# Normalisations and probability scaling as two-input VectorE instructions with a broadcast operand

### What is the reference?

```python
sim = einsum('ncs,nds->ncd', key, query) * KC ** (-0.5)      # KC = 128
sim = softmax(sim, axis=1)
context = einsum('ncd,nds->ncs', sim, value)
...
x = x + tanh(g_xattn[0]) * attention(ctx, ctx, layernorm(x))
x = x + tanh(g_ffn[0]) * ffn(layernorm(x), gate_w, up_w, down_w, fc1_w, fc2_w, expert_w, gamma, beta)
# ffn(h): layernorm(relu(h @ up_w)**2 @ down_w
#                   + ((h @ fc1_w) @ expert_w * sum of the two largest of h @ gate_w) @ fc2_w) * gamma + beta
```

### What was edited?

q is now only centred, not scaled: the factor 1/sqrt(variance + eps) goes into the scale of the exponential, together with 1/sqrt(128), which is why the variance is multiplied by 128 ahead of the root. The centring, the normalisation of h and the product of the probabilities with gate / sum read their factor as a second, broadcast input. The probabilities are no longer stored scaled; high part and remainder are both made from the unscaled ones, and the cast to the high part falls away. In the prologue VectorE's list is also reordered. The tile `weight` and the semaphore `weight_ready` are new, `probs_ready` is gone.

```diff
@@ -629,8 +630,9 @@
 
             def exponentials(n, b):
                 act.wait_ge(neg_max_ready, nth(n, b))
+                act.wait_ge(rstd_ready["x"], nth(n, b))
                 src = down_bank[b][:, 0:TOK] if is_first(n) else probs[:, b, :]
-                act.activation(probs[:, b, :], src, ACT.Exp, bias=neg_max[:, b, :], scale=SCALE,
+                act.activation(probs[:, b, :], src, ACT.Exp, bias=neg_max[:, b, :], scale=rstd["x"][:, b, :],
                                accum_out=exp_sum[:, b, :]).then_inc(exp_ready, 1)
 
             def hT_hi_part(n, b):
@@ -769,19 +771,24 @@
                 wait_apart(dve, stats_ready[k], nth(g, b))
                 dve.bn_aggr(moments[k][:, b, :], stats[k][:, b, :]).then_inc(moments_ready[k], 1)
                 dve.wait_ge(moments_ready[k], nth(g, b))
-                dve.tensor_scalar(rstd[k][:, b, :], moments[k][:, b, 1:2], EPS, None, ALU.add
-                                  ).then_inc(var_ready[k], 1)
+
+                if k == "x":
+                    dve.tensor_scalar(rstd[k][:, b, :], moments[k][:, b, 1:2], EPS, float(TOK), ALU.add, ALU.mult
+                                      ).then_inc(var_ready[k], 1)
+                else:
+                    dve.tensor_scalar(rstd[k][:, b, :], moments[k][:, b, 1:2], EPS, None, ALU.add
+                                      ).then_inc(var_ready[k], 1)
 
             def q_stats(n, b):
                 wait_apart(dve, x_loaded[b], 16 * (n + 1))
                 layernorm_stats("x", xs[:, PAIR * n + b, :], n, b)
 
             def make_q(n, b):
-                dve.wait_ge(rstd_ready["x"], nth(n, b))
+                dve.wait_ge(moments_ready["x"], nth(n, b))
                 if not is_first(n):
                     dve.wait_ge(hT_made, nth(n, b) - PAIR)
-                dve.tensor_scalar(normed[:, b, :], xs[:, PAIR * n + b, :], moments["x"][:, b, 0:1],
-                                  rstd["x"][:, b, :], ALU.subtract, ALU.mult).then_inc(q_ready, 1)
+                dve.tensor_tensor(normed[:, b, :], xs[:, PAIR * n + b, :],
+                                  moments["x"][:, b, 0:1].to_broadcast([P, HID]), ALU.subtract).then_inc(q_ready, 1)
 
             def ctxT_lo_part(n, b):
                 dve.wait_ge(ctxT_hi_ready, nth(n, b))
@@ -805,34 +812,32 @@
 
             def negate_max(n, b):
                 dve.wait_ge(row_max_ready, nth(n, b))
-                dve.tensor_scalar(neg_max[:, b, :], row_max[:, b, :], -SCALE, None, ALU.mult
+                dve.wait_ge(rstd_ready["x"], nth(n, b))
+                dve.tensor_scalar(neg_max[:, b, :], row_max[:, b, :], rstd["x"][:, b, :], -1.0, ALU.mult, ALU.mult
                                   ).then_inc(neg_max_ready, 1)
 
             def score_max(n, b):
                 rows_max(n, b)
                 negate_max(n, b)
 
-            def make_probs_hi(n, b):
+            def make_probs(n, b):
 
                 dve.wait_ge(exp_ready, nth(n, b))
                 dve.reciprocal(exp_inv[:, b, :], exp_sum[:, b, :]).then_inc(exp_inv_ready, 1)
                 dve.wait_ge(exp_inv_ready, nth(n, b))
                 if is_first(n):
                     dve.wait_ge(tanh_ready, 1)
-                dve.tensor_scalar(probs[:, b, :], probs[:, b, :], exp_inv[:, b, :], gates[:, 0:1],
-                                  ALU.mult, ALU.mult).then_inc(probs_ready, 1)
-                dve.wait_ge(probs_ready, nth(n, b))
+                dve.tensor_scalar(weight[:, b, :], exp_inv[:, b, :], gates[:, 0:1], None, ALU.mult
+                                  ).then_inc(weight_ready, 1)
+                dve.wait_ge(weight_ready, nth(n, b))
                 if not is_first(n):
                     dve.wait_ge(attended, nth(n, b) - PAIR)
-                dve.tensor_copy(probs_hi[:, b, :], probs[:, b, :]).then_inc(probs_hi_ready, 1)
-
-            def make_probs_lo(n, b):
+                dve.tensor_tensor(probs_hi[:, b, :], probs[:, b, :], weight[:, b, :].to_broadcast([P, TOK]), ALU.mult
+                                  ).then_inc(probs_hi_ready, 1)
                 dve.wait_ge(probs_hi_ready, nth(n, b))
-                rest(probs_lo[:, b, :], probs[:, b, :], probs_hi[:, b, :], probs_lo_ready)
-
-            def make_probs(n, b):
-                make_probs_hi(n, b)
-                make_probs_lo(n, b)
+                dve.scalar_tensor_tensor(out=probs_lo[:, b, :], in0=probs[:, b, :], scalar=weight[:, b, :],
+                                         in1=f32(probs_hi[:, b, :]), op0=ALU.mult, op1=ALU.subtract
+                                         ).then_inc(probs_lo_ready, 1)
 
             def add_attended(n, b):
                 at = xs[:, PAIR * n + b, :]
@@ -850,8 +855,10 @@
             def make_h(n, b):
                 dve.wait_ge(rstd_ready["x1"], nth(n, b))
                 dve.wait_ge(qT_made, nth(n, b))
-                dve.tensor_scalar(normed[:, b, :], xs[:, PAIR * n + b, :], moments["x1"][:, b, 0:1],
-                                  rstd["x1"][:, b, :], ALU.subtract, ALU.mult).then_inc(h_ready, 1)
+                dve.scalar_tensor_tensor(out=normed[:, b, :], in0=xs[:, PAIR * n + b, :],
+                                         scalar=moments["x1"][:, b, 0:1],
+                                         in1=rstd["x1"][:, b, :].to_broadcast([P, HID]),
+                                         op0=ALU.subtract, op1=ALU.mult).then_inc(h_ready, 1)
 
             def hT_lo_part(n, b):
                 dve.wait_ge(hT_hi_ready, nth(n, b))
@@ -955,18 +962,16 @@
             qT_lo_part(0, 1)
             score_max(0, 0)
             fc1T_lo_part(0)
-            make_probs_hi(0, 0)
-            rows_max(0, 1)
-            make_probs_lo(0, 0)
-            negate_max(0, 1)
+            make_probs(0, 0)
+            score_max(0, 1)
+            make_x1(0, 0)
+            make_probs(0, 1)
             fc1T_lo_part(1)
-            make_probs(0, 1)
-            make_x1(0, 0)
+            make_h(0, 0)
             latW_lo_part(0)
-            make_h(0, 0)
-            latW_lo_part(1)
             add_attended(0, 1)
             x1_stats(0, 1)
+            latW_lo_part(1)
             hT_lo_part(0, 0)
             make_h(0, 1)
             ctxT_lo_part(1, 0)
```

More of the change, by code:

```diff
@@ L134, in flamingo_block @@
         exp_inv = sb("exp_inv", [P, PAIR, 1])
+        weight = sb("weight", [P, PAIR, 1])
         row_max = sb("row_max", [P, PAIR, 1])
@@ L190, in flamingo_block @@
         exp_inv_ready = sem("exp_inv_ready")
-        probs_ready = sem("probs_ready")
+        weight_ready = sem("weight_ready")
         probs_hi_ready = sem("probs_hi_ready")
```

### What did one profiled run look like?

One profiled execution on the slowest core, in us unless ns is written; L12 is line 12 of the kernel. 1 busy time (PEld: TensorE's weight loads), 2 busy tenths in 40 slices (PEclk: granted clock), 3 DMA queues, 4 the chain that ended last, 5 costly groups with the idle time before them and its releaser, 6 DMA issues.

```text
span 168.8 us, 3007 instructions
## 1 busy us (share of the span) xinstructions
PE 154.0 (91%) x1044; PEld 140.7 (83%) x1044; DVE 116.8 (69%) x244; ACT 71.7 (43%) x126; POOL 60.0 (36%) x57
## 2 busy tenths in 40 slices
PE   7879564999999999999999999999999999999960
PEld 7667353999998879999988789999987899989950
DVE  1799899786638889885477997963779973123443
ACT  3567541979576020784530116747301145720100
POOL 1367439568864643333001442440005420000202
PEclk9999999999999999999999999999999999999998
DMA  5799991500041000244000001100000011000101
GB/s 177 222 361 327 333 364 34 181 0 4 0 137 51 0 4 24 88 140 124 0 2 0 0 0 62 62 0 0 0 0 4 0 62 62 4 0 0 62 0 62
DMA packets 8985, 12.46 MB, mean 74 GB/s; under 512 B 1424, under 2 KB 4496, under 8 KB 8976
## 3 DMA queue, kind: packets, MB, share of 16 engines
q1 hardware_dynamic: 8976, 12.34, 22.6%
HBM read 10.24 MB, written 2.10 MB: 73 GB/s over the span
## 4 chain that ended last, share of the span: by engine, by line
PE 64%; DVE 19%; issue 9%; POOL 4%; DMA 2%; POOLq 1%; DVEq 0%
PE up_bank L370 9%; PE up_bank L372 9%; PE up_bank L371 9%; DVE normed L853 6%; PE down_bank L370 5%; PE down_bank L372 5%; PE down_bank L371 5%; PE routed_banks L370 4%; PE routed_banks L372 4%; PE routed_banks L371 4%; DVE stats_x L768 3%; POOL rstd_x L1031 3%; PE ctx_bank L377 3%; PE down_bank L421 2%; DVE xs L840 2%
## 5 line engine op out<-in xcount | busy, mean ns | idle before, releaser
L370 PE MATMUL up_bank<-hT_hi,up_hi 128*128 128x256 f32 x128 | 36.8, 287 | 0.0
L372 PE MATMUL up_bank<-hT_hi,up_lo 128*128 128x256 f32 x128 | 36.2, 283 | 0.0
L371 PE MATMUL up_bank<-hT_lo,up_hi 128*128 128x256 f32 x128 | 36.2, 283 | 0.0
L1031 POOL TENSOR_TENSOR rstd_x<-rstd_x,neg_half 128x1 f32<-128x1 f32 x16 | 8.8, 551 | 52.7 <-DVE rstd_x L772 52.6
L370 PE MATMUL down_bank<-down_hi,act_hi 128*128 128x512 f32 (+1 forms) x72 | 27.1, 376 | 0.0
L372 PE MATMUL down_bank<-down_hi,act_lo 128*128 128x512 f32 (+1 forms) x72 | 26.4, 367 | 0.0
L371 PE MATMUL down_bank<-down_lo,act_hi 128*128 128x512 f32 (+1 forms) x72 | 26.4, 366 | 0.0
L371 PEld LDWEIGHTS up_bank<-hT_lo,up_hi 128*128 128x128 f32 x128 | 24.5, 191 | 0.2
L370 PEld LDWEIGHTS up_bank<-hT_hi,up_hi 128*128 128x128 f32 x128 | 24.4, 191 | 0.2
L372 PEld LDWEIGHTS up_bank<-hT_hi,up_lo 128*128 128x128 f32 x128 | 24.4, 191 | 0.0
L764 DVE TENSOR_TENSOR act_lo<-act,act_hi 128x512 fp32r<-128x512 f32 x16 | 11.4, 714 | 15.3 <-ACT act L659 15.3
(11 more groups left out here) (140 smaller groups left out, 335.1 us busy)
## 6 DMA issues: line engine op xcount, KB each, us to landing
xs<-in_x_dram SPq DMA_DIRECT2D x8, 256.0 KB, 2.9
ctx<-in_ctx_dram SPq DMA_DIRECT2D x8, 256.0 KB, 3.1
raw<-in_L_ffn_up_w_dram SPq DMA_DIRECT2D x4, 512.0 KB, 7.0
raw<-in_L_ffn_down_w_dram SPq DMA_DIRECT2D x4, 512.0 KB, 7.3
out_dram<-xs SPq DMA_DIRECT2D x7, 256.0 KB, 2.0
raw<-in_L_ffn_fc_w_dram SPq DMA_DIRECT2D x2, 512.0 KB, 6.0
raw_expert<-in_L_ffn_expert_w_dram SPq DMA_DIRECT2D x1, 256.0 KB, 5.9
gamma<-in_L_ffn_ln_gamma_dram SPq DMA_DIRECT2D x1, 256.0 KB, 6.3
```

The lines of the kernel that those rows point to most:

```text
L370: pe.matmul(to, a_hi, b_hi, start=begins, stop=False)
L371: pe.matmul(to, a_hi, b_lo, start=False, stop=False)
L372: mm = pe.matmul(to, a_lo, b_hi, start=False, stop=ends)
L1031: pool.tensor_tensor(rstd[k][:, b, :], rstd[k][:, b, :], neg_half[:], ALU.pow).then_inc(rstd_ready[k], 1)
```

### How long did it take before?

| what | value |
|---|---|
| time, median of 3 runs (all three) | 171.26 us (172.57, 171.26, 170.95) |
| span of the profiled execution (its own time is not listed apart from the three) | 168.8 us |
| TensorE matmul busy | 154.0 us (91%) |
| VectorE busy | 116.8 us (69%) |
| ScalarE busy | 71.7 us (43%) |
| GpSimd busy | 60.0 us (36%) |
| TensorE's granted clock, share of full speed | 0.997 |
| TensorE busy from 64 to 99 us | 34.94 of 35.00 us |
| TensorE waiting for the two normalised h of group 0 | 3.1 and 2.1 us |
| TensorE waiting for the second normalised q of group 0 | 1.2 us |

### What did the forecast say?

TensorE was taken to hardly pause from about 30 to 154 us, with VectorE mattering only in the first 30 us and h's layer norm. Loop +1.2 and prologue +1.2 us gave 173.6 us, between 170.3 and 175.4.

### What happened to the run time?

The edit cost 6.2% of the run time.

The changed kernel takes 182.66 us (median of 4 runs, 181.36 to 183.65), the kernel before 171.62 us in the same comparison. The ratio is 1.062, with a 95% interval of 1.055 to 1.069: the change costs about 11 us. The profiled execution took 183.65 us, the longest of the four; its span is 181.3 us, against 168.8 us for the span of before, so the two traces lie 12.5 us apart. In some executions, of before too, TensorE was granted a lower clock for longer; the ratios leave those runs out.

The account below looks back on a forecast made before the run.

Parts of the forecast that it names:

- the prologue's term of the sum: First 30 us: +1.2 us as a likely mean of an up projection some 2 us later and a 0.4 us saving.
- The collision: Prologue, about 17.5 us: image 1's probabilities meet GpSimd's inverse root and 2.34 us split of up0; up projection some 2 us later.
- case without collision: Prologue: image 1's probabilities slip through on VectorE, saving about 0.4 us; no separate chance given.
- what q saves: Prologue: q no longer waits for its inverse root, about 1.2 us, but TensorE then waits for the second pair's context.
- The loop's step: Three loop iterations: both normalisations of h 0.2 us longer with no slack before TensorE's transposes, 0.4 us each, +1.2 us.
- the broadcast operand: VectorE's new forms read two SBUF tensors: same wait behind GpSimd expected, and 0.2 us more per normalisation of h.
- The rival way: VectorE: broadcast operand causes no wait, no collision occurs, earlier q comes through: 170.2 us; no separate chance given.
- a hold there: Prologue, about 17.5 us: image 1's probabilities on VectorE meet GpSimd's inverse root; no separate size given.

### Why was the prediction wrong?

The forecast was a slower kernel, 173.6 us with a range up to 175.4; it took 182.66. The direction was right and the mechanism was largely the one foreseen. The step that failed is the prologue's term of the sum: it was put at +1.2 us, a mean of an up projection that begins some 2 us later and of a small saving, and it measured +8.6.

**The main cause.** VectorE's prologue list was reordered, so that the second remainder (low part) of fc1, on which both products with the expert weights wait, comes after image 0's x1 and image 1's probabilities. That remainder started at 22.56 us instead of 14.03, TensorE stood 5.8 us in front of the expert products, and the first up projection began at 40.19 instead of 31.60 us. The new order alone, with the old instructions, made the kernel 3.8% longer than before (178.66 us); the old order with all the new instructions 2.4% (175.99 us). Moving that one remainder back in front of x1 took the 5.8 us wait away and brought the kernel from 6.2% above before to 2.8%.

**The collision was foreseen, not its price.** The prediction had image 1's probabilities meet GpSimd's split of up0, a weight of the up projection, the remainder of fc1 ready at 20.5 us, and the up projection some 2 us later; and it averaged that with a case without collision. The collision came: the remainder of the probabilities was held 2.40 us. It was no matter of chance, because the new order itself sets it off: GpSimd splits up0 right behind the power for x1, for which x1's statistics are needed, and VectorE goes on from these to the probabilities. In all four traces in which VectorE goes from x1 to these probabilities, their remainder started 0.08 to 0.16 us behind that split. Two things made the price larger than 2 us.

- The list ran later than it was taken to. The probabilities were put at about 17.5 us and began at 19.47, so the remainder of fc1 was ready at 23.24 instead of 20.5. VectorE idled 2.75 us ahead of x1, because TensorE's attention product waits behind the transposes of the next context, and TensorE waited 2.7 us for that context to be loaded (0.3 before). The prediction had said that this load would take back what q saves; it did not carry it on to the remainder that now queues behind x1. The load of that context was issued 0.56 us later than before (9.85 against 9.29), after a remainder of v on GpSimd, and TensorE could begin on it at 15.34 us against 13.75; why the load itself also took longer was not tried.
- The clock was left out of the sum. A remainder ready at 20.5 us instead of 14.71 and an up projection only 2 us later means that TensorE's later waits, 3.1 and 2.1 us for h, were to take up most of the delay. These waits did go, and 1.9 us in front of W came in their place, but the clock took back what was gained: its mean was 0.57, 0.50 and 0.57 in the three stretches from 15 to 30 us, after TensorE's waits, and there the 512-column products started every 0.43 us instead of 0.23. From the first expert product to the first up projection it took 16.90 us, 16.65 before. With the waits filled by idle products the clock was at 1.00 from 15 us on, that stretch took 12.66 us and the kernel 178.8: about 4 of the 11 us. The trace of before gave no price for this: its waits of 3.1 and 2.1 us had left the clock at 1.00.

**A term was missing.** After the prologue TensorE lost another 2.2 us once, in group 0, that the prediction had not seen. The two-input centring of q takes 0.68 us alone instead of 0.54. Held behind one GpSimd split of a down weight it ended so late that VectorE's next remainder started 0.09 us behind the following split instead of 0.26 us ahead of it, and was held 2.88 us instead of running 0.68. With q centred by one input, in the old order, the remainder started ahead of the split again and the wait disappeared; the kernel was 1.3% above before instead of 2.4%, with intervals that overlap.

**The loop's step held.** The prediction gave 0.4 us to each of the three passes, 1.2 in all, since the second h ended 0.06 us before TensorE used it and both normalisations were to be 0.2 us longer. They were 0.20 and 0.26 us longer in the pass g = 1, and TensorE waited 0.5 us three times, 1.6 us in all; with h normalised as before these waits were gone, though the runs of that kernel spread too far to show the gain in its time.

**What it said of the broadcast operand held.** A second input that repeats one value per partition waits for GpSimd like any other: 0.68 us alone and 2.89 held for q, 0.74 and 2.41 for h. The rival way, that a broadcast operand does not make VectorE wait, is out. The Trainium skill, page "SBUF — State Buffer", section "Who interferes with whom", says that a VectorE instruction with two SBUF inputs contends with a GpSimd instruction that reads SBUF, and that the order of issue decides who blocks. The trace agrees: the remainder that started 0.09 us behind the split took 2.88 us, the one that, with q centred by one input, started 0.29 us ahead of it took 0.68 us.

### What carries over to other kernels?

An engine that works through a list in order pays for every wait in front of an entry: before moving an entry back, ask who waits for it and what the entries now ahead of it wait for. Changing a one-input VectorE instruction into a two-input one does not free it from GpSimd: both were held, and the two-input form is longer where nothing holds it (0.54 to 0.68 us, 0.55 to 0.74). When a change opens a wait of some microseconds on TensorE, allow for the work behind it running at half clock: here that was about 4 of 11 us.

### What did the runs show of the hardware?

- GpSimd's small power instruction did not hold VectorE: the probabilities' high part ran from 19.91 us for its usual 0.29 us while the power of 128x1 values is recorded from 19.63 to 20.18, a span that is rough on this engine. The prediction had expected a hold there.
- A wait alone did not tell whether the clock falls: the kernel before had 3.1 us of it from 19.4 us at a clock of 1.00, the changed kernel was at 0.50 from 16 to 29 us, after 2.7 us of waiting that ended at 15.34.
- A few tenths of a microsecond in the order of start, 0.09 us behind a split instead of 0.26 ahead of it, were worth 2.2 us of TensorE's time: that wait in group 0 stands in all five traces with the two-input centring of q and in none of the three with one input.
